# Value weights ahead of the second half of x, and a new order of work, in a kernel of two attentions on eight cores

## The chip, the cores and the metric

The kernel runs on the eight cores of one Trainium2 chip, four on each of two dies. Each core takes its own rows of the input and none waits for another. The metric is device time in microseconds (us) of the slowest core; a run's time is its span, from the first instruction to the last, and what lies around it. The engines of a core are TensorE (matmuls, PE in the rows, its weight loads PEld), VectorE (DVE), ScalarE (ACT), GpSimd (POOL) and SyncE (SP), which issues the transfers.

## The reference

Two cross-attentions follow each other on `x` (4 x 1024 x 256), both against one context of 154 rows; the second has 16 heads of 64, a causal mask, an output projection, a residual and a layer norm. All is float32.

```python
def attention_0(left, right, Wq, Wk, Wv):
    q, k, v = left @ Wq, right @ Wk, right @ Wv
    attn = softmax(q @ k.T * 256 ** -0.5)
    return attn @ v + left

def attention_1(Q, K, V, W_Q, W_K, W_V, W_O, gamma, beta):
    Qh, Kh, Vh = heads(Q @ W_Q), heads(K @ W_K), heads(V @ W_V)
    attn = softmax(Qh @ Kh.T / sqrt(64) + causal_mask)
    x = Q + concat(attn @ Vh) @ W_O
    return layernorm(x) * gamma + beta

y = attention_0(x, ctx, L0_Wq, L0_Wk, L0_Wv)
out = attention_1(y, ctx, ctx, L1_W_Q, L1_W_K, L1_W_V, L1_W_O, gamma, beta)
```

## The kernel before

A core has 512 rows of one batch, in four tiles of 128 (t), and the 16 heads in four groups (g) of four, two pairs to a group; a step s is one group and one tile, 16 in all. The context's 154 rows are a main block of 128 and a tail of 26, padded to 32. To keep float32 precision at TensorE's faster float32 form, operands are split into a high (rounded) part and a low part (whole minus high), and a product is three matmuls: high by high, high by low, low by high. Names with `_hi` and `_lo` are these splits.

The first attention: `keys0` and `mix` fold the query and key weights into the context, `scores0 t` makes the scores of a tile straight from x (two tiles to each half of x), `max0`, `exp0`, `inverse0` and `norm0` are the softmax, `turn0 t` turns its probabilities, `values0_main` and `values0_tail` are the values (they read the context and `wv0_s`), and `y 0`, `y 1` are the output's two halves, to which VectorE adds x (`y_add`); then it is split (`y_hi`, `y_lo`). The second attention: `keys g` (plain float32 products, eight matmuls, line 976), `queries p` for eight pairs (six matmuls, lines 964 and 969), `scores s pair`, softmax on VectorE (`max`, `inverse`), ScalarE (`exp`) and GpSimd (`norm`), `turn s` (the probabilities turned, then copied by `turned_out` on ScalarE or VectorE), `attend_tail`, `attend`, and `project p t`, which adds one pair's part of the output projection for one tile into a bank that `keep t` first fills with y. For the last group, attend is done in halves (`attend_half`). `moments`, `centre`, `deviation`, `rstd` and `result` are the layer norm of the tiles (0, 1), 2 and 3, and each result goes out in a transfer.

Two tables written out by hand (by a planner, outside of the kernel) set the work. `ORDERS` (line 79) is each engine's sequence of jobs; an engine runs its sequence as it stands, one job behind the other, and waits on semaphores for what a job needs. `PLACES` (line 47) gives each product one of eight PSUM banks; `free_bank` (line 979) makes TensorE wait until the bank's user before has been emptied, which `emptied` (line 323) names: for the turned tail `turn0_tail` that is its low part on VectorE (`pt0_lo` at 2), for `scores` the two exponentials of that tile.

All weights and inputs of a core lie in one array, `packed`, in the sequence of `BLOCKS` (line 35). SP issues one transfer for each block, in that sequence, on one queue (line 354): `head` (the first key weights and the context), `wq0`, the two halves of x, `wv0`, and then the second attention's weights, `wk0`, `wq0_cols`, `wk1`, `wv0_cols`, `wv1_cols`, `wq1_cols`, the mask, `wo0`, `wo1` and the norm's factors. The blocks `x0`, `x1` and `wv0` have one size, 512 floats for each of 128 partitions. `scores_first` (line 1027) waits for its half of x at the tiles 0 and 2, `values_first` (line 1014) for `wv0`.

The second attention's weights are rounded and split on the core, a quarter at a time: `wq_hi c`, `wv_hi c`, `wo_hi c` (roundings, on whichever engine lists them) and `wq_lo c`, `wv_lo c`, `wo_lo c` (on GpSimd); `queries p` waits for `wq_lo` p // 2, `values h` for four parts of wv. `keys_twice` and `queries_twice` copy parts to the other half of the partitions.

```python
            def free_bank(*user):
                before = bank_before(user)
                if before and before[0] != "warm":
                    pe.wait_ge(*emptied(before))
...
            def attend_first(m):
                pe.wait_ge(values0_lo, 2)
                free_bank("y", m)
```

Of the kernel before, what the change touches and what calls it, by code (L numbers as in the profile page):

```python
# [34 lines left out]
BLOCKS = (("head", KD * D + KD * JZ), ("wq0", KD * D), ("x0", N), ("x1", N), ("wv0", KD * D), ("wk0", KD * HALF),  # L35
# [13 lines left out]
    ("warm",): "scores0", ("attend", 0): "scores1", ("attend", 1): "job1", ("attend", 2): "job0",  # L49
    ("attend", 3): "scores1", ("attend", 4): "job1", ("attend", 5): "turned_tail",  # L50
    ("attend_half", 6, 0): "turned_main", ("attend_half", 6, 1): "scores0", ("attend_half", 7, 0): "turned_tail",
    ("attend_half", 7, 1): "turned_main", ("keys", 0): "job0", ("keys", 1): "scores0", ("keys", 2): "turned_tail",
    ("keys", 3): "turned_main", ("queries", 0): "scores1", ("queries", 1): "job0", ("queries", 2): "job1",
    ("queries", 3): "scores1", ("queries", 4): "acc0", ("queries", 5): "scores0", ("queries", 6): "job0",
    ("queries", 7): "job1", ("scores", 0, 0): "turned_main", ("scores", 0, 1): "scores0",
    ("scores", 1, 0): "scores1", ("scores", 1, 1): "acc1", ("scores", 10, 0): "turned_tail",
    ("scores", 10, 1): "acc1", ("scores", 11, 0): "scores0", ("scores", 11, 1): "turned_main",
    ("scores", 12, 0): "acc1", ("scores", 12, 1): "job0", ("scores", 13, 0): "job1",
    ("scores", 13, 1): "turned_main", ("scores", 14, 0): "scores0", ("scores", 14, 1): "scores1",
    ("scores", 15, 0): "job0", ("scores", 15, 1): "scores1", ("scores", 2, 0): "turned_tail",  # L60
    ("scores", 2, 1): "job0", ("scores", 3, 0): "scores0", ("scores", 3, 1): "acc0",
    ("scores", 4, 0): "turned_tail", ("scores", 4, 1): "turned_main", ("scores", 5, 0): "scores1",
    ("scores", 5, 1): "job1", ("scores", 6, 0): "turned_main", ("scores", 6, 1): "acc1",
    ("scores", 7, 0): "turned_tail", ("scores", 7, 1): "job0", ("scores", 8, 0): "turned_main",
# [8 lines left out]
    ("values", 1): "turned_tail", ("values0_main",): "turned_tail", ("values0_tail",): "acc0",
    ("values_tail",): "acc1", ("y", 0): "job1", ("y", 1): "scores1",
# [12 lines left out]
        scores 8 1, queries 6, scores 9 0, turn 5, scores 9 1, turn 6, keep 0, keep 1, project 0 1, turn 7,  # L87
        project 1 0, scores 10 0, project 0 0, queries 7, attend_tail 2, scores 10 1, scores 11 0,
        attend_tail 3, scores 11 1, attend 2, attend 3, scores 12 0, turn 8, scores 12 1, turn 9,
        scores 13 0, scores 13 1, project 3 1, turn 10, project 3 0, turn 11, project 2 0, project 1 1,  # L90
# [1231 lines left out]
```

## Time and profile before

| what | value |
|---|---|
| median of the runs shown (2; 87.29 to 87.80) | 87.54 us |
| the profiled execution | 88.03 us |
| its span on the slowest core, core 2 | 86.2 us |
| spans of the eight cores | 84.9 to 86.2 us |
| TensorE busy on core 2 | 80.3 us (93%), 548 matmuls |
| VectorE, ScalarE, GpSimd busy | 65.2, 62.7, 56.5 us |
| read from HBM by a core | 6.01 MB |

Times in the rows count from the start of the core's span. A timeline's row gives start, length, engine, line, operation, what it writes and reads, its shape and count, and in brackets how long the engine had been idle before it and for what. The length of a matmul in a timeline includes its drain, while the next one has begun; the chain of waits counts each matmul from the end of the one before.

### The profile page before, as it was taken

To read this page: it belongs to the slowest core of one execution; us is meant where nothing else is said; L and a number is where in the kernel's file an instruction comes from. 1 tells how busy PE (TensorE), PEld (TensorE's weight loads), DVE (VectorE), ACT (ScalarE), POOL (GpSimd) and SP (SyncE) were. 2 spreads that over 40 slices of the span, in tenths; PEclk is the share of its full clock that TensorE was granted. 3 is DMA by queue.
4 is the path that set the end of the run, shared out by engine and by line. 5 is a ranking of instruction groups with operands and counts; after the bars stand their busy time and mean duration, and the time that the engine had idled before them with its cause. 6 is when DMAs were issued, how large, how long until landed. Compare 5 with 4: busy or idle time off the path is not lost.

```text
span 86.2 us, 1727 instructions; the slowest of 8 cores (84.9 to 86.2 us)
## 1 busy us (share of the span) xinstructions
PE 80.3 (93%) x548; PEld 67.5 (78%) x548; DVE 65.2 (76%) x157; ACT 62.7 (73%) x212; POOL 56.5 (66%) x78
## 2 busy tenths in 40 slices
PE   5999899799999999999999999999999999999910
PEld 5999677686889878898828998839995596997900
DVE  1002557979899999999999998899996593269990
ACT  6011438947499999999999999998796887954110
POOL 4998000998995799999969899597467439400000
PEclk9999999999999999999999999999999999999997
DMA  1899989999400000000000000000000000000321
GB/s 25 290 93 301 306 314 342 298 302 350 176 0 8 0 0 8 0 0 0 0 0 4 0 8 0 0 0 0 4 0 0 0 8 0 0 0 0 115 68 61
DMA packets 2744, 6.63 MB, mean 77 GB/s; under 512 B 304, under 2 KB 944, under 8 KB 2736
## 3 DMA queue, kind: packets, MB, share of 16 engines
q1 hardware_dynamic: 2736, 6.54, 24.4%
q8 instruction: 4, 0.07, 0.3%
q14 instruction: 4, 0.03, 0.1%
HBM read 6.01 MB, written 0.52 MB: 76 GB/s over the span
## 4 chain that ended last, share of the span: by engine, by line
PE 77%; DMA 9%; DVE 8%; issue 2%; SPq 1%
PE acc L952 10%; DMA x_halves<-packed_dram 9%; PE job L964 5%; PE scores L1150 4%; PE scores L964 4%; PE job L1185 3%; PE turned_tail L976 2%; PE job L969 2%; PE turned_main L952 2%; PE scores L969 2%; PE scores L1185 2%; PE turned_tail L952 2%; DVE x_halves L867 2%; DVE yT L882 2%; DVE stats L856 2%
## 5 line engine op out<-in xcount | busy, mean ns | idle before, releaser
L407 POOL TENSOR_TENSOR probs<-exps,inv_sums 128x512 f32<-128x512 f32 (+1 forms) x32 | 21.7, 700 | 7.4 <-DVE inv_sums L813 7.4
L413 POOL TENSOR_TENSOR wq_lo<-wq_raw,wq_hi 128x512 fp32r<-128x512 f32 x4 | 5.1, 1289 | 6.9 <-DVE wq_hi L751 6.9
L590 ACT ACTIVATE exps<-scores,neg_max 128x154 f32<-128x154 f32 x20 | 7.8, 409 | 0.9 <-DVE neg_max L807 0.8
L952 PE MATMUL acc<-wo_hi,cT_hi 128*128 128x256 f32 x24 | 7.5, 315 | 0.0
L952 PE MATMUL acc<-wo_hi,cT_lo 128*128 128x256 f32 x24 | 6.7, 281 | 0.0
L952 PE MATMUL acc<-wo_lo,cT_hi 128*128 128x256 f32 x24 | 6.7, 279 | 0.0
L413 POOL TENSOR_TENSOR wo_lo<-wo_raw,wo_hi 128x512 fp32r<-128x512 f32 x4 | 5.1, 1286 | 1.1 <-DVE wo_hi L756 1.1
L413 POOL TENSOR_TENSOR cT_lo<-pt_main,cT_hi 128x512 fp32r<-128x512 f32 x4 | 5.6, 1396 | 0.0
L952 PEld LDWEIGHTS acc<-wo_hi,cT_hi 128*128 128x128 f32 x24 | 4.5, 189 | 0.8 <-issue 0.8
L1150 PE MATMUL scores<-ident,probs 128*128 128x128 f32 x32 | 4.9, 275 | 0.0
L989 PE MATMUL scores<-yT 128*128 128x128 f32 x16 | 3.8, 431 | 1.1 <-DVE yT L885 1.1
L807 DVE TENSOR_REDUCE neg_max<-scores 128x2 f32<-128x308 f32 x10 | 4.6, 472 | 0.2
L590 ACT ACTIVATE exps<-turned_main,neg_max 128x154 f32<-128x154 f32 x12 | 4.7, 418 | 0.0
L590 ACT ACTIVATE exps<-job,neg_max 128x154 f32<-128x154 f32 x12 | 4.6, 398 | 0.1
L700 DVE TENSOR_SCALAR keys<-turned_main 128x154 f32<-128x154 f32 x1 | 0.3, 317 | 5.8 <-PE turned_main L976 5.8
L952 PEld LDWEIGHTS acc<-wo_lo,cT_hi 128*128 128x128 f32 x24 | 4.6, 190 | 0.0
L952 PEld LDWEIGHTS acc<-wo_hi,cT_lo 128*128 128x128 f32 x24 | 4.5, 188 | 0.0
L590 ACT ACTIVATION_READ_ACCUMULATOR exps<-scores,neg_max 128x1 f32 x20 | 4.5, 225 | 0.0
L989 PEld LDWEIGHTS scores<-yT 128*128 128x128 f32 x16 | 3.5, 330 | 1.1 <-DVE yT L885 1.1
L696 DVE TENSOR_TENSOR pt_tail<-job,pt_tail 64x256 fp32r<-64x256 f32 (+2 forms) x7 | 3.7, 535 | 0.2
L590 ACT ACTIVATE exps<-turned_tail,neg_max 128x154 f32<-128x154 f32 x10 | 3.9, 403 | 0.1
L590 ACT ACTIVATE exps<-acc,neg_max 128x154 f32<-128x154 f32 x10 | 3.9, 409 | 0.0
(315 smaller groups left out, 299.6 us busy)
## 6 DMA issues: line engine op xcount, KB each, us to landing
pt_main<-packed_dram SPq DMA_DIRECT2D x4, 512.0 KB, 11.2
wq_raw<-packed_dram SPq DMA_DIRECT2D x2, 512.0 KB, 11.6
wo_raw<-packed_dram SPq DMA_DIRECT2D x2, 512.0 KB, 14.7
x_halves<-packed_dram SPq DMA_DIRECT2D x2, 256.0 KB, 7.1
out_dram<-yT SPq DMA_DIRECT2D x4, 128.0 KB, 1.7
head<-packed_dram SPq DMA_DIRECT2D x1, 416.0 KB, 3.4
wq_s<-packed_dram SPq DMA_DIRECT2D x1, 256.0 KB, 4.7
wv_s<-packed_dram SPq DMA_DIRECT2D x1, 256.0 KB, 8.0
```

The lines of the kernel that those rows point to most:

```text
L407: last = pool.tensor_tensor(dst, exps[:, s % RING, :, first:first + width], inv_sums[:, t, :].unsqueeze(2).broadcast_to([P, HG, width]), A ...
L413: return pool.tensor_tensor(dst, whole, hi.bitcast(F32), ALU.subtract)
L590: last = act.activation(exps[:, s % RING, h, :], bank_of("scores", s, pair)[:, a * J:(a + 1) * J], ACT.Exp, bias=neg_max[:, t, h:h + 1], a ...
L696: return dve.tensor_tensor(dst, whole, hi.bitcast(F32), ALU.subtract)
L807: dve.tensor_reduce(neg_max[:, t, 2 * pair:2 * pair + 2], two, AX.X, ALU.max, negate=True)\
L856: dve.bn_stats(stats[:, t, :], sums_of(t)).then_inc(stats_ready, 1)
L952: last = pe.matmul(dst, a, b, start=start and k == 0 and m == 0, stop=stop and k == n - 1 and m == 2, skip_group_check=not (start and stop))
L964: pe.matmul(dst, left[k][m], right[k][0], start=k == 0 and m == 0, stop=False, skip_group_check=not stop)
L969: last = pe.matmul(dst, left[k][0], right[k][1], start=False, stop=stop and k == n - 1, skip_group_check=not stop)
L989: pe.matmul(bank_of("warm")[:, 0:P], zeros, zeros, start=True, stop=True)
L1150: last = pe.transpose(bank_of("turn", s)[:, h * P:(h + 1) * P], probs[:, s % RING, h * JM:(h + 1) * JM], ident[:, :])
L1185: last = pe.matmul(rows[a * DK:(a + 1) * DK, :], v_main[:, (HG * g + h) * DK:(HG * g + h + 1) * DK], pt_main[:, g % 2, h, :], start=False, ...
```

## The change

The block `wv0` is moved ahead of `x1` in `BLOCKS` and in SP's issues, and `values0_main` ahead of `scores0 2` in TensorE's order. `PLACES` and all four `ORDERS` are new throughout; no function of the engines is changed. Of the new orders, these parts differ most: `keys 1` stands behind `y 1`; `y 0` lies in `acc1` behind `scores0 1`, and `y 1` in `acc0` behind `turn0_tail`; the rounding of the context goes from ScalarE to GpSimd's first place; ScalarE takes `wq_hi 0` ahead of the turned block and `wo_hi 0`, `wv_hi 3`, `wq_hi 2` ahead of `queries_hi 2` and the first exponentials; `keys_lo 0` and `keys_lo 1` on VectorE stand behind `y_lo`; `wq_hi 3` is GpSimd's sixth job; `values 0`, `turn 0` and `turn 1` come nearer to `scores 4`; and `keep 3` and `project 3 3` come ahead of the last half of attend. ScalarE has ten `turned_out` and VectorE six in both versions. The diff, cut:

```diff
-BLOCKS = (("head", KD * D + KD * JZ), ("wq0", KD * D), ("x0", N), ("x1", N), ("wv0", KD * D), ("wk0", KD * HALF),
+BLOCKS = (("head", KD * D + KD * JZ), ("wq0", KD * D), ("x0", N), ("wv0", KD * D), ("x1", N), ("wk0", KD * HALF),
...
-    ("scores0", 0): "scores0", ("scores0", 1): "job1", ("scores0", 2): "job0", ("scores0", 3): "acc1",
-    ("turn", 9): "scores0", ("turn0_main",): "scores1", ("turn0_tail",): "job1", ("values", 0): "turned_main",
-    ("values_tail",): "acc1", ("y", 0): "job1", ("y", 1): "scores1",
...
+    ("scores", 8, 1): "job1", ("scores", 9, 0): "acc1", ("scores", 9, 1): "scores1", ("scores0", 0): "acc0",
+    ("turn0_main",): "job0", ("turn0_tail",): "acc0", ("values", 0): "acc1", ("values", 1): "scores1",
+    ("values0_main",): "job1", ("values0_tail",): "scores0", ("values_tail",): "scores1", ("y", 0): "acc1",
+    ("y", 1): "acc0",
...
 ORDERS = {
     "tensor": """
-        warm, keys0, mix, scores0 0, scores0 1, scores0 2, values0_main, scores0 3, turn0 0, values0_tail,
-        turn0 1, turn0 2, turn0 3, keys 0, keys 1, y 0, y 1, keys 2, queries 0, queries 1, scores 0 0,
-        queries 2, scores 0 1, scores 1 0, scores 1 1, scores 2 0, scores 2 1, keys 3, scores 3 0,
-        scores 3 1, queries 3, values_tail, values 0, scores 4 0, turn 0, scores 4 1, scores 5 0,
-        queries 4, scores 5 1, turn 1, turn 2, scores 6 0, turn 3, values 1, scores 6 1, queries 5,
-        attend_tail 0, scores 7 0, scores 7 1, attend_tail 1, attend 0, attend 1, scores 8 0, turn 4,
...
-        attend_half 6 0, attend_half 7 0, turn 14, project 0 2, project 4 2, turn 15, project 6 1,
-        project 3 2, project 7 1, project 6 0, attend_half_tail 6 1, project 7 0, attend_half_tail 7 1,
-        attend_half 6 1, attend_half 7 1, keep 3, project 2 3, project 1 3, project 6 2, project 0 3,
-        project 7 2, project 6 3, project 5 3, project 3 3, project 4 3, project 7 3""",
...
+        warm, keys0, mix, scores0 0, scores0 1, values0_main, scores0 2, scores0 3, turn0 0, values0_tail,
+        turn0 1, turn0 2, turn0 3, keys 0, y 0, y 1, keys 1, keys 2, queries 0, queries 1, scores 0 0,
+        queries 2, scores 0 1, scores 1 0, scores 1 1, scores 2 0, scores 2 1, keys 3, queries 3,
+        scores 3 0, scores 3 1, values_tail, turn 0, scores 4 0, values 0, turn 1, queries 4, turn 2,
+        scores 4 1, turn 3, queries 5, scores 5 0, scores 5 1, values 1, attend_tail 0, attend_tail 1,
+        scores 6 0, scores 6 1, attend 0, attend 1, scores 7 0, scores 7 1, turn 4, queries 6, scores 8 0,
...
+        attend_half_tail 7 0, keep 3, attend_half 6 0, attend_half 7 0, turn 15, project 3 3, project 6 1,
+        project 6 0, project 7 1, project 7 0, attend_half_tail 6 1, project 5 2, attend_half_tail 7 1,
+        attend_half 6 1, attend_half 7 1, project 2 3, project 6 2, project 7 2, project 1 3, project 4 3,
+        project 6 3, project 5 3, project 0 3, project 7 3""",
...
     "scalar": """
-        keys0_out, mix_out, exp0 0, exp0 1, exp0 2, exp0 3, ctx_hi, values0_hi, turn0_hi, keys_hi 0,
-        keys_hi 1, y_hi 0, y_hi 1, keys_hi 2, queries_hi 0, queries_hi 1, keys_twice 1, wv_hi 2,
-        queries_hi 2, exp 0 0, exp 0 1, exp 1 0, exp 1 1, keys_hi 3, exp 2 0, queries_hi 3, exp 2 1,
...
+        keys0_out, mix_out, exp0 0, exp0 1, exp0 2, exp0 3, values0_hi, wq_hi 0, turn0_hi, keys_hi 0,
+        y_hi 0, y_hi 1, keys_hi 1, keys_hi 2, queries_hi 0, keys_twice 1, queries_hi 1, wo_hi 0, wv_hi 3,
+        wq_hi 2, queries_hi 2, exp 0 0, exp 0 1, exp 1 0, exp 1 1, keys_hi 3, queries_hi 3, exp 2 0,
...
     "vector": """
-        keys0_out, mix_out, max0 0, max0 1, inverse0 0, norm0 0, inverse0 1, max0 2, norm0 1, inverse0 2,
-        max0 3, norm0 2, inverse0 3, norm0 3, values0_lo, wq_hi 0, wq_hi 1, turn0_lo, keys_lo 0, y_add 0,
-        y_add 1, y_lo 0, y_lo 1, keys_lo 1, queries_lo 0, keys_lo 2, queries_lo 1, max 0 0, max 0 1,
...
+        keys0_out, mix_out, max0 0, inverse0 0, norm0 0, max0 1, max0 2, inverse0 1, max0 3, norm0 1,
+        inverse0 2, inverse0 3, norm0 2, norm0 3, wq_hi 1, values0_lo, turn0_lo, y_add 0, y_add 1, y_lo 0,
+        y_lo 1, keys_lo 0, keys_lo 1, queries_lo 0, keys_lo 2, queries_lo 1, max 0 0, max 0 1, max 1 0,
...
     "gpsimd": """
-        wq_lo 0, wq_lo 1, wv_hi 0, ctx_lo, wv_hi 1, wq_hi 2, wv_lo 0, wq_lo 2, wv_lo 1, wv_hi 3, wv_lo 2,
-        norm 0, queries_twice 2, norm 1, queries_twice 3, wv_lo 3, wq_hi 3, norm 2, norm 3, wo_hi 0,
...
+        ctx_hi, ctx_lo, wq_lo 0, wv_hi 0, wq_lo 1, wq_hi 3, wv_hi 1, wv_lo 0, wo_hi 1, wv_hi 2, wv_lo 1,
+        wq_lo 2, queries_twice 2, norm 0, norm 1, queries_twice 3, wv_lo 2, norm 2, norm 3, wv_lo 3,
...
 
             block_in(head[:, :], "head", head_in)
             block_in(flat(wq0_s[:, :, :]), "wq0", wq0_in)
-            for half in range(2):
-                block_in(flat(x_halves[:, half, :, :]), f"x{half}", xT_in[half])
+            block_in(flat(x_halves[:, 0, :, :]), "x0", xT_in[0])
             block_in(flat(wv0_s[:, :, :]), "wv0", wv0_in)
+            block_in(flat(x_halves[:, 1, :, :]), "x1", xT_in[1])
             block_in(flat(wk_s[0]), "wk0", wk_in[0])
             block_in(flat(wq_raw[0][:, :, :]), "wq0_cols", wq_in[0])
             block_in(flat(wk_s[1]), "wk1", wk_in[1])

```

## Rows read from the trace of the kernel before

**Rows 1.** The head of the page, all eight cores.
```profile
span 86.2 us, 1727 instructions; the slowest of 8 cores (84.9 to 86.2 us)
```

**Rows 2.** Busy time of each engine by stretch, core 2: us, engines, clock, DMA share, GB/s.
```profile
26.00:46.00 20.00, 19.98 (x145) 16.04 (x145) 19.32 (x45) 19.80 (x81) 17.69 (x25) 1.00 0.01 2
```

**Rows 3.** Timeline of TensorE, 9 to 11 us: start, us, engine, line, operation, idle before.
```profile
9.93 0.79 PE L1035 MATMUL job<-mix,x_halves 128*128 128x154 f32 x4 [0.33 <-DMA x_halves<-packed_dram]
...
10.63 1.13 PE L976 MATMUL turned_tail<-wv_s,head 128*128 128x256 f32 x4
```

**Rows 4.** The chain that ended last, ahead of y: start, us, what.
```profile
15.36 1.05 PE scores L976 x8
16.40 0.58 issue
```

**Rows 5.** The same chain through the first two queries.
```profile
20.11 1.13 PE scores L964 x4
21.24 0.72 PE scores L969 x2
21.95 0.92 PE job L964 x4
22.87 0.45 PE job L969 x2
```

**Rows 6.** Timeline at the end, TensorE and VectorE.
```profile
82.02 0.28 PE L952 MATMUL scores<-wo_hi,cT_lo 128*128 128x256 f32 x1
82.34 0.43 DVE L856 BATCH_NORM_STATS2 stats<-scores 128x6 f32<-128x256 f32 x1
```

**Rows 7.** The same chain, landing of x's second half and a later score tile.
```profile
2.12 7.77 DMA x_halves<-packed_dram
...
11.76 0.53 PE acc L1035 x4
```

**Rows 8.** Instructions on the tile wv_s, the first attention's value weights.
```profile
L357 SPq DMA_DIRECT2D wv_s<-packed_dram x1: 432/432/432, 2.6 to 2.6; - x1
...
DMA to landing us min/median/max: 8.0/8.0/8.0
```

**Rows 9.** Timeline of VectorE, 14 to 19 us.
```profile
14.68 0.76 DVE L751 CAST wq_hi<-wq_raw 128x512 fp32r<-128x512 f32 x2
...
16.20 0.68 DVE L696 TENSOR_TENSOR pt_tail<-job,pt_tail 32x512 fp32r<-32x512 f32 x1
...
18.18 0.69 DVE L740 TENSOR_TENSOR yT<-job,x_halves 128x512 f32<-128x512 f32 x1 [0.23 <-PE job L1059]
```

**Rows 10.** Timeline of ScalarE, 14 to 26 us.
```profile
14.34 0.60 ACT L484 ACTIVATE q_last<-scores 128x512 fp32r<-128x512 f32 x1 [0.34 <-PE job L1047]
...
21.99 0.60 ACT L484 ACTIVATE qT_hi<-scores 128x512 fp32r<-128x512 f32 x1 [0.65 <-PE scores L969]
23.36 0.60 ACT L484 ACTIVATE qT_hi<-job 128x512 fp32r<-128x512 f32 x1 [0.77 <-PE job L969]
...
24.96 0.63 ACT L484 ACTIVATE cT_hi<-pt_main 128x512 fp32r<-128x512 f32 x1
...
25.50 0.58 ACT L484 ACTIVATE qT_hi<-job 128x512 fp32r<-128x512 f32 x1
25.97 0.39 ACT L590 ACTIVATE exps<-turned_main,neg_max 128x154 f32<-128x154 f32 x1
```

**Rows 11.** Instructions on the tile wo_raw, the output weights.
```profile
L357 SPq DMA_DIRECT2D wo_raw<-packed_dram x2: 554/632/710, 7.7 to 8.2; - x2
...
DMA to landing us min/median/max: 14.4/14.7/15.1
```

**Rows 12.** Timeline of GpSimd near 20 us.
```profile
19.92 0.94 POOL L418 CAST wq_hi<-wq_raw 128x512 fp32r<-128x512 f32 x1 [0.30 <-DMA wq_raw<-packed_dram]
```

**Rows 13.** The chain near 34 us, two score tiles.
```profile
33.14 0.14 PE turned_tail L1135
...
34.05 0.38 PE turned_main L1135
```

More of the change, by code:

```diff
@@ L48 @@
     ("keys0", 0): "job0", ("keys0", 1): "turned_main", ("mix", 0): "job1", ("mix", 1): "turned_tail",
[L49 to L64, printed above, removed]
@@ L70 @@
-    ("turn", 15): "scores1", ("turn", 2): "scores0", ("turn", 3): "acc1", ("turn", 4): "turned_tail",
-    ("turn", 5): "acc0", ("turn", 6): "scores0", ("turn", 7): "turned_main", ("turn", 8): "job1",
-    ("turn", 9): "scores0", ("turn0_main",): "scores1", ("turn0_tail",): "job1", ("values", 0): "turned_main",
-    ("values", 1): "turned_tail", ("values0_main",): "turned_tail", ("values0_tail",): "acc0",
-    ("values_tail",): "acc1", ("y", 0): "job1", ("y", 1): "scores1",
+    ("warm",): "scores0", ("attend", 0): "job1", ("attend", 1): "acc0", ("attend", 2): "scores1",
@@ new lines @@
+    ("attend", 3): "acc1", ("attend", 4): "scores0", ("attend", 5): "turned_tail",
+    ("attend_half", 6, 0): "turned_tail", ("attend_half", 6, 1): "job1", ("attend_half", 7, 0): "job1",
+    ("attend_half", 7, 1): "scores0", ("keys", 0): "job1", ("keys", 1): "turned_tail", ("keys", 2): "scores0",
+    ("keys", 3): "acc0", ("queries", 0): "acc1", ("queries", 1): "acc0", ("queries", 2): "scores1",
+    ("queries", 3): "turned_main", ("queries", 4): "turned_main", ("queries", 5): "job0",
+    ("queries", 6): "turned_tail", ("queries", 7): "scores0", ("scores", 0, 0): "turned_tail",
@@ new lines @@
+    ("scores", 0, 1): "turned_main", ("scores", 1, 0): "job0", ("scores", 1, 1): "acc1",
+    ("scores", 10, 0): "turned_tail", ("scores", 10, 1): "job1", ("scores", 11, 0): "turned_main",
+    ("scores", 11, 1): "job0", ("scores", 12, 0): "turned_main", ("scores", 12, 1): "acc1",
+    ("scores", 13, 0): "job0", ("scores", 13, 1): "job1", ("scores", 14, 0): "turned_main",
+    ("scores", 14, 1): "scores1", ("scores", 15, 0): "job0", ("scores", 15, 1): "turned_main",
+    ("scores", 2, 0): "job1", ("scores", 2, 1): "scores0", ("scores", 3, 0): "turned_tail",
@@ new lines @@
+    ("scores", 3, 1): "job0", ("scores", 4, 0): "scores0", ("scores", 4, 1): "acc0", ("scores", 5, 0): "scores0",
+    ("scores", 5, 1): "turned_tail", ("scores", 6, 0): "turned_main", ("scores", 6, 1): "acc1",
+    ("scores", 7, 0): "scores0", ("scores", 7, 1): "scores1", ("scores", 8, 0): "turned_main",
+    ("scores", 8, 1): "job1", ("scores", 9, 0): "acc1", ("scores", 9, 1): "scores1", ("scores0", 0): "acc0",
+    ("scores0", 1): "acc1", ("scores0", 2): "scores1", ("scores0", 3): "turned_main", ("tail", 0): "job1",
@@ new lines @@
+    ("tail", 1): "job0", ("tail", 2): "turned_tail", ("tail", 3): "job1", ("tail_last",): "turned_main",
+    ("turn", 0): "acc0", ("turn", 1): "job0", ("turn", 10): "scores1", ("turn", 11): "scores0",
+    ("turn", 12): "scores1", ("turn", 13): "job0", ("turn", 14): "scores1", ("turn", 15): "scores0",
+    ("turn", 2): "turned_tail", ("turn", 3): "acc1", ("turn", 4): "turned_main", ("turn", 5): "acc1",
+    ("turn", 6): "scores0", ("turn", 7): "turned_main", ("turn", 8): "scores0", ("turn", 9): "job1",
@@ L86 @@
-        attend_tail 0, scores 7 0, scores 7 1, attend_tail 1, attend 0, attend 1, scores 8 0, turn 4,
[L87 to L90, printed above, removed]
@@ new lines @@
+        turn 5, keep 0, scores 8 1, keep 1, project 1 1, scores 9 0, turn 6, project 0 0, turn 7,
+        scores 9 1, queries 7, scores 10 0, project 0 1, scores 10 1, project 1 0, scores 11 0,
+        attend_tail 2, attend_tail 3, scores 11 1, attend 2, attend 3, turn 8, scores 12 0, turn 9,
+        project 2 0, scores 12 1, project 3 1, project 2 1, turn 10, scores 13 0, scores 13 1, scores 14 0,
+        turn 11, keep 2, project 3 0, project 2 2, project 1 2, project 3 2, project 0 2, scores 14 1,
@@ new lines @@
+        attend_tail 4, scores 15 0, attend_tail 5, attend 4, attend 5, scores 15 1, turn 12, project 4 1,
+        turn 13, project 5 1, project 4 0, turn 14, project 5 0, attend_half_tail 6 0, project 4 2,
+        attend_half_tail 7 0, keep 3, attend_half 6 0, attend_half 7 0, turn 15, project 3 3, project 6 1,
+        project 6 0, project 7 1, project 7 0, attend_half_tail 6 1, project 5 2, attend_half_tail 7 1,
+        attend_half 6 1, attend_half 7 1, project 2 3, project 6 2, project 7 2, project 1 3, project 4 3,
```

54 lines of the change are left out of this document (23 added, 31 removed).

## The prediction

> **What bounds the kernel now.** I read the page's head first: the slowest of eight cores has a span of 86.2 us and the fastest 84.9 [rows 1], so the latest core counts, here core 2. The profiled execution took 88.03 us, which is 1.83 us around the span, and the runs shown have a median of 87.54; so the sum is made on the profile, and 0.49 is taken off at its end. Then the table of stretches: between 26 and 46 us TensorE is busy 19.98 and ScalarE 19.80 of 20.00 us [rows 2]. Neither has time to spare there, so a lead that only one of them wins ahead of 26 us is lost again at the next bank or exponential that the other has not reached; the smaller of the two leads goes through. Third, the timeline and the chain ahead of 26 us, where TensorE still waits in three places: 0.33 us for x's second half [rows 3], 0.58 ahead of the first product of y [rows 4], and inside the first queries, whose six products last 1.13 + 0.72 = 1.85 us where the next six last 0.92 + 0.45 = 1.37 [rows 5]. Last, the end: TensorE's last matmul starts at 82.02 and lasts 0.28, VectorE's last statistics start at 82.34 [rows 6], 0.04 us later. What follows them is unchanged, so a lead of TensorE arrives in the time if VectorE's closing work moves with it.
>
> **The change, part by part**, on core 2.
>
> *The load.* The two blocks are of one size, so they change places in SP's row and no other block moves. x's second half lands at 2.12 + 7.77 = 9.89 [rows 7], the value weights at 2.6 + 8.0 = 10.6 [rows 8]. Afterwards the weights should land near 9.89 and x near 10.6. TensorE takes its matmuls in order, and the new order asks for the weights at the very place where the old one asked for x, so the wait of 0.33 stays; the last two score tiles and everything behind them are queued behind the waiting product. What goes is smaller: the four products that start at 9.93 hold TensorE for 0.70 us, until 10.63 [rows 3], while four of the same line last 0.53 later on [rows 7]; the 0.17 between is the old wait for the weights. In the new order the value product (1.13 us with its drain [rows 3]) covers the 0.7 us until x lands. I take -0.15. The bounds: -0.50 if both waits go, and +0.70 if the weights land no earlier than they do now.
>
> The Trainium skill (DMA: Bandwidth & Descriptors, section "Queues, rings and completion order") says that transfers issued by one engine need not complete first in, first out, since each is spread over several rings. By the rows these two blocks land in order, 0.7 us apart; by the rule they could land together, near 10.6, and this part would be +0.70 in place of -0.15, which is a rival below.
>
> *The way to y.* Today keys 0 and keys 1 (1.05 us each) fill TensorE until 16.40, and y 0 waits 0.58 until 16.98 [rows 4]. The cause is y 0's bank, job1, which before held the turned tail and is free only when VectorE's low part of that ends, 16.20 + 0.68 = 16.88 [rows 9]. Afterwards y 0 sits in acc1, free since the first softmax, and stands ahead of keys 1. VectorE has one rounding of wq there in place of two (0.76 for both [rows 9], so -0.38); ScalarE gets the other ahead of its copy of the turned block, which today starts at 14.34 after 0.34 idle [rows 10]. With some 0.6 of rounding (0.63 is the nearest row, 24.96) put into 0.34 idle the copy starts some 0.2 later and ends near 15.1. VectorE's two low parts (0.7 each) then end near 16.5, not 16.88. TensorE finishes keys 0 at 15.36, does two products of y 0 (0.23 each, as 0.92 for four [rows 5]), waits 0.1 for the first low part, does one, waits some 0.45 for the second, and ends y 0 at 16.85, y 1 at 17.75, keys 1 at 18.8 and keys 2 at 19.85. Lost are 0.55 in place of 0.58; I take -0.05. The bounds are -0.4 (ScalarE's rounding fits its gap whole) and +0.4 (the whole 0.6 delays the copy).
>
> *The first queries.* y 0 is complete near 16.9 and not 17.9, so VectorE's addition starts near 17.1 in place of 18.18 [rows 9]; with keys_lo 0 moved behind both splits of y, its high and low parts are there near 20.3, ahead of the low products of queries 0 at 20.8. The cover is keys 1, which now stands between y and the queries. The 1.85 - 1.37 = 0.48 goes; if the cover fails it is 0. I take -0.48. TensorE's lead at queries 1 is 0.15 + 0.05 + 0.48 = 0.68 us.
>
> *ScalarE ahead of the first exponential.* Here part of the lead is given back. Today ScalarE goes from 21.99 (queries_hi 0) to the first exponential at 25.97, 3.98 us, with 0.77 idle ahead of queries_hi 1 [rows 10]. The new order moves keys_twice 1 into that idle time and puts three roundings (wo 0, wv 3, wq 2) where one stood (wv 2): two more at 25.50 - 24.96 = 0.54 [rows 10], 1.08 us. From 21.99 - 0.68 = 21.31: 21.31 + 3.98 - 0.77 + 1.08 = 25.60. The lead is 0.37. wo 0 brings a new wait into ScalarE's row, with queries_hi 2 and every exponential queued behind it: that block lands between 7.7 + 14.4 = 22.1 and 8.2 + 15.1 = 23.3 [rows 11], and ScalarE comes to it near 23.4, so it is covered, with little to spare.
>
> *GpSimd.* Rounding wq 3 now stands sixth and waits for its block, which today ends an idle time at 19.92 [rows 12]; the value splits behind it come later, but none is asked for ahead of 30 us, and the context's rounding, now first, fills time in which GpSimd idles. I count 0, with one rounding of 0.94 [rows 12] as the high bound.
>
> *The middle and the end.* From the first exponential on, the numbers of exponentials, of copies of turned blocks (ten on ScalarE, six on VectorE) and of matmuls remain; banks and neighbours are new, and I can't read their cost. The largest stall that the old order shows there is a first product of a score tile that holds the chain 0.38 and not 0.14 [rows 13]; I bound the middle by twice such a stall, 0.5 either way, and take 0. At the end ten projections and keep 3 follow project 7 0 today, nine, project 5 2 among the tails, and one half tail more afterwards: the same within 0.1. Project 6 2 comes second and no longer third after the last attention and may wait 0.1 to 0.3 for its split, while VectorE's chain stays as long as TensorE's. I take +0.05.
>
> **The sum.** The smaller lead, 0.37, less 0.05, is 0.32: 88.03 - 0.32 = 87.71 on the profile, less 0.49 is 87.2 us against the median of 87.54.
>
> **The rivals.**
> *The whole lead comes through.* If the new order has enough for TensorE to do that needs no exponential (values and turns are moved forward), the 0.68 and one old stall of 0.24 go: -0.9, 86.6. For it: most of the middle was laid anew. Against it: ScalarE's 19.80 of 20.00 [rows 2].
> *ScalarE starts its exponentials late: slower.* If TensorE's lead at queries 1 is under 0.31 us, the 1.08 of added roundings outweighs the 0.77 of idle time used, and the first exponential comes after 25.97; a landing of wo 0 after 23.4 adds its lateness one for one. With no lead it is +0.31; with wo 0 later by 0.5, near +0.8. As ScalarE is full afterwards this stays to the end: 87.9 to 88.4, say 88.2. For it: two more copies on the engine that is full next. Against it: its idle 0.65 and 0.77 just ahead [rows 10].
> *The swap does not do what it says.* If the weights land with x near 10.6, the load costs +0.70, the lead is 0.53 - 0.70 = -0.17, the first exponential comes 0.17 + 0.31 = 0.48 late, and with the 0.05 of the end the time is 88.1.
> *Nothing is left.* New stalls in the middle use the lead up: 87.5.
>
> **How the numbers follow.** Forecast 0.42, whole lead 0.20, late exponentials 0.16, swap without effect 0.08, nothing left 0.14. The range reaches from 86.2 (the whole lead and most of the middle's 0.5) to 88.3 (just over the late exponentials' value); beyond it I leave 0.2. A measurement of this kernel can tell about 2% from no change, that is 85.8 and 89.3. Faster than that needs 1.75 us, more than all the waits that I found, 0.33 + 0.17 + 0.58 + 0.48 = 1.56, and through a full ScalarE: 0.04. Slower than that needs late exponentials and new stalls of the middle together: 0.06. Within it: 0.90.
>
> **What would show it.** The first exponential of the second attention on the slowest core near 25.6 shows the sum right, after 26.0 the slower rival. The value product starting where x's scores started, behind a DMA wait on a late core, shows the swap worth little. The first queries should last 1.4 us and not 1.85, and the idle time between y 0's products should be 0.55 in all. The forecast is wrong if the time from the first exponential to TensorE's last matmul changes by more than 0.5 us either way: then the new middle, which I took as neutral, decides.

## The result, and the profile after

The changed kernel takes 96.23 us (95.34 to 97.97, 11 runs) against 87.82 (87.29 to 88.72, 10 runs): a ratio of 1.092, interval 1.087 to 1.097. Here and below, ratios and their intervals are of fast runs alone, medians and ranges of all runs. Forecast were 87.2 us and a range that ended at 88.3. The change makes the kernel 8.4 us slower, and one instruction makes most of that.

The cores first (span, mean granted clock). One of the eight is quick and serves as a control; over this kernel's twelve executions, the profiled one among them, a core is quick twice in 96.

```profile
core 2: 94.7 us, clock 0.964
...
core 6: 84.5 us, clock 0.996
```

Busy time by stretch, core 2 (us, then PE, PEld, DVE, ACT, POOL, the granted clock, DMA share, GB/s). These stretches answer to [rows 2], where TensorE and ScalarE were busy 19.98 and 19.80 of 20 us:

```profile
30.00:35.00 5.00, 5.00 (x57) 4.09 (x56) 4.77 (x11) 4.94 (x22) 5.00 (x8) 1.00 0.01 3
35.00:40.00 5.00, 4.11 (x27) 3.46 (x25) 5.00 (x1) 4.76 (x12) 5.00 (x7) 1.00 0.00 0
40.00:45.00 5.00, 0.30 (x1) 0.30 (x2) 4.86 (x9) 0.92 (x5) 1.10 (x1) 0.92 0.00 0
45.00:50.00 5.00, 5.00 (x14) 4.03 (x14) 3.29 (x6) 2.08 (x7) 0.51 (x1) 0.50 0.00 0
50.00:55.00 5.00, 5.00 (x29) 3.45 (x28) 4.02 (x10) 4.14 (x17) 2.67 (x5) 0.90 0.00 0
```

VectorE is 5.00 of 5.00 busy from 35 to 40 us with one instruction. Its timeline on core 2 names it, and the timeline of GpSimd beside it shows what ran meanwhile (start, us, engine, line, operation, idle before):

```profile
34.13 0.48 DVE L806 TENSOR_REDUCE neg_max<-scores 128x2 f32<-128x308 f32 x1
34.52 6.86 DVE L755 CAST wo_hi<-wo_raw 128x512 fp32r<-128x512 f32 x1
```

```profile
33.60 2.67 POOL L406 TENSOR_TENSOR probs<-exps,inv_sums 128x512 f32<-128x512 f32 x4
36.24 1.27 POOL L412 TENSOR_TENSOR cT_lo<-pt_main,cT_hi 128x512 fp32r<-128x512 f32 x1
37.47 1.29 POOL L412 TENSOR_TENSOR wq_lo<-wq_raw,wq_hi 128x512 fp32r<-128x512 f32 x1
38.71 1.16 POOL L456 CAST cT_hi<-qT_hi 128x512 fp32r<-128x512 f32 x2
39.84 1.26 POOL L412 TENSOR_TENSOR wo_lo<-wo_raw,wo_hi 128x512 fp32r<-128x512 f32 x1
```

This is wo_hi 2, a rounding of 128 x 512 numbers from SBUF to SBUF. In the kernel before it took 0.43 us on each core, near 64 us; there, on core 2:

```profile
64.61 0.43 DVE L756 CAST wo_hi<-wo_raw 128x512 fp32r<-128x512 f32 x1
```

In the changed kernel it starts in the middle of an unbroken run of GpSimd and ends at 41.38, 0.28 after that run's last instruction (39.84 + 1.26 = 41.10). Seven cores have it at 6.85 to 6.95 us. On core 6 it took 0.51 (start 33.02), and the core's span is 84.5. GpSimd did not pause there either: the first of its four norm instructions ended at 33.24, the rounding at 33.53, again 0.29 later, and the second instruction, 0.35 long on core 2, took 0.55.

```profile
33.20 0.55 POOL L406 TENSOR_TENSOR probs<-exps,inv_sums 128x104 f32<-128x104 f32 x1
```

TensorE's timeline on core 2 shows what was behind it: the next score tile needs a bank that a copy of VectorE empties, and that copy stands behind the rounding. The two rows ahead of the wait show the pace at the full clock; the last line is VectorE's copy.

```profile
37.69 0.39 PE L963 MATMUL job<-yT_hi,wq_hi 128*128 128x512 f32 x1
37.92 0.40 PE L963 MATMUL job<-yT_hi,wq_lo 128*128 128x512 f32 x1
...
38.76 0.34 PE L1140 MATMUL scores<-keys_hi,cT_hi 128*128 128x154 f32 x2
44.70 0.62 PE L1134 MATMUL turned_tail<-keys_lo,qT_hi 128*128 128x308 f32 x1 [5.59 <-DVE pt_main L827]
45.12 0.54 PE L1140 MATMUL turned_tail<-keys_hi,cT_lo 128*128 128x154 f32 x2
45.46 0.71 PE L951 MATMUL scores<-cT_hi,ctx_hi 128*128 128x512 f32 x1
45.97 0.63 PE L951 MATMUL scores<-cT_lo,ctx_hi 128*128 128x512 f32 x1
46.40 0.63 PE L951 MATMUL scores<-cT_hi,ctx_lo 128*128 128x512 f32 x1
46.83 0.63 PE L951 MATMUL scores<-cT_hi,ctx_hi 128*128 128x512 f32 x1
```
```profile
43.97 0.68 DVE L827 COPY pt_main<-turned_tail 128x512 f32<-128x512 f32 x1
```

After 5.59 us of idleness the granted clock is 0.50 between 45 and 50 us, the lower of its two levels, and 0.90 in the next five: matmuls of 512 columns start 0.43 apart (45.97, 46.40, 46.83), not 0.23 (37.69, 37.92). That gives up 5 x 0.50 + 5 x 0.10 = 3.0 us of full speed; with the wait it is 8.6, and the span of core 2 grew by 94.7 - 86.2 = 8.5.

A second, smaller wait is early, in the place of [rows 4]. First TensorE, then VectorE, core 2:

```profile
13.19 0.27 PE L1046 MATMUL acc<-ident,probs 128*32 128x128 f32 x1
15.10 1.28 PE L975 MATMUL job<-head,pt_main 128*128 128x154 f32 x8 [1.64 <-DVE v_main_lo L695]
```

```profile
14.20 0.43 DVE L750 CAST wq_hi<-wq_raw 128x512 fp32r<-128x512 f32 x1 [1.28 <-DMA wq_raw<-packed_dram]
14.54 0.41 DVE L695 TENSOR_TENSOR v_main_lo<-job,v_main_hi 128x256 fp32r<-128x256 f32 x1
```

Keys 0 now uses job1, the bank of values0_main; VectorE empties that behind wq_hi 1, and wq_hi 1 waits for the query columns to land. Over the eight cores this wait is 0.27 to 1.64 us, 0.27 on core 6.

### The profile page after: what moved, and what is told of

Same layout as the page of the kernel before. It is cut to its first block, busy times and chain, and to the rows that moved or that the text cites. A ratio compares the mean times of both kernels' runs of the same rounds, so it can differ in the third digit from the quotient of the medians.

```text
span 94.7 us, 1728 instructions; the slowest of 8 cores (84.5 to 94.7 us)
## 1 busy us (share of the span) xinstructions
PE 82.5 (87%) x548; PEld 69.8 (74%) x548; DVE 71.5 (75%) x156; ACT 64.5 (68%) x214; POOL 55.2 (58%) x77
## 4 chain that ended last, share of the span: by engine, by line
PE 56%; ACT 12%; DMA 11%; issue 8%; DVE 7%; SPq 3%
DMA wq_raw<-packed_dram 11%; PE acc L951 9%; ACT exps L589 6%; PE scores L951 6%; PE scores L1149 4%; SPq L356 3%; ACT qT_hi L483 2%; PE scores L1184 2%; PE acc L963 2%; PE acc L1184 2%; DVE v_tail_rest L695 2%; ACT keys_hi L483 2%; PE turned_main L1134 2%; PE job L975 1%; PE turned_main L1140 1%
## 5 line engine op out<-in xcount | busy, mean ns | idle before, releaser
L456 POOL CAST cT_lo<-qT_hi 128x512 fp32r<-128x512 f32 (+1 forms) x4 | 2.3, 611 | 8.4 <-ACT qT_hi L483 8.4
L589 ACT ACTIVATE exps<-job,neg_max 128x154 f32<-128x154 f32 x18 | 7.0, 408 | 0.0
L755 DVE CAST wo_hi<-wo_raw 128x512 fp32r<-128x512 f32 x1 | 6.9, 6857 | 0.0
L1134 PE MATMUL turned_tail<-keys_lo,qT_hi 128*128 128x308 f32 x2 | 0.9, 464 | 5.6 <-DVE pt_main L827 5.6
L589 ACT ACTIVATE exps<-turned_main,neg_max 128x154 f32<-128x154 f32 x14 | 5.4, 396 | 0.4 <-DVE neg_max L806 0.3
L589 ACT ACTIVATE exps<-scores,neg_max 128x154 f32<-128x154 f32 x14 | 5.3, 396 | 0.4 <-DVE neg_max L806 0.4
L806 DVE TENSOR_REDUCE neg_max<-turned_main 128x2 f32<-128x308 f32 x7 | 3.3, 477 | 2.4 <-PE turned_main L1140 2.3
L1134 PEld LDWEIGHTS turned_tail<-keys_lo,qT_hi 128*128 128x128 f32 x2 | 0.5, 237 | 5.9 <-DVE pt_main L827 5.7
L806 DVE TENSOR_REDUCE neg_max<-job 128x2 f32<-128x308 f32 x9 | 4.1, 469 | 0.6 <-PE job L1140 0.5
```

What stands on the lines that cost most here:

```text
L589: last = act.activation(exps[:, s % RING, h, :], bank_of("scores", s, pair)[:, a * J:(a + 1) * J], ACT.Exp, bias=neg_max[:, t, h:h + 1], a ...
L755: dve.tensor_copy(wo_s[0][:, rows, :], wo_raw[:, rows, :]).then_inc(wo_hi[c], 1)
L806: dve.tensor_reduce(neg_max[:, t, 2 * pair:2 * pair + 2], two, AX.X, ALU.max, negate=True)\
L1134: pe.matmul(both, qT[0][:, p % 4, rows], keys[1][:, p, :], start=True, stop=False, skip_group_check=True)
```

## The experiments

My theory: the long rounding is held by GpSimd's work, on whichever core GpSimd does not pause; this makes nearly all of the loss, and the early wait the rest. Rivals: the rounding is slow in itself; the new orders of the middle are bad beside it; the moved load is at fault.

**1. The rounding off VectorE.**
```diff
-  vector: max 4 0, wo_hi 2, values_tail_lo
+  vector: max 4 0, values_tail_lo
-  gpsimd: norm 9, wo_lo 2, norm 10
+  gpsimd: norm 9, wo_hi 2, wo_lo 2, norm 10
```


> The changed kernel with one job moved: the rounding of the output weights' third quarter (wo_hi 2) goes from VectorE, where it took 6.86 us in place of the 0.43 of the kernel before, to GpSimd, just ahead of its low part. Theory 1 (that one VectorE instruction is held while GpSimd works without a pause, and all the rest follows from it): the 5.6 us of TensorE's wait, the stretch at the lower clock and the 6.9 us instruction all go; 86 to 87.5 us, ratio to the kernel before 0.98 to 1.00. Theory 2 (the new banks and orders of the middle keep TensorE waiting, and the long instruction is only where it shows): the wait moves to another instruction, 93 us or more.

Measured: 88.86 us, ratio 1.014 (1.002 to 1.027); spans 85.1 to 87.2. No pause of TensorE near 40 us is left. One moved instruction takes the ratio from 1.092 to 1.014, which is some 7 of the 8.4 us; expected were 0.98 to 1.00, so a part of the loss has another cause. What stays: the early wait (0.27 to 1.61 us on seven cores, 1.61 on core 6), and a granted clock of 0.81 that begins at 20 to 21 us (on two cores at 12) and ends at 28 or 36; between 20 and 36 us the kernel before has 1.00 on every core. TensorE by stretch, core 6:

```profile
12.00:16.00 4.00, 2.38 (x19) 1.00 1.06 320
16.00:20.00 4.00, 4.00 (x26) 1.00 0.96 288
20.00:26.00 6.00, 6.00 (x30) 0.85 0.34 130
26.00:36.00 10.00, 10.00 (x81) 0.81 0.02 3
```

**2. The same rounding as a maximum of a tile with itself**, so that VectorE reads two inputs in SBUF instead of copying one.
```diff
-  dve.tensor_copy(wo_s[0][:, rows, :], wo_raw[:, rows, :])
+  dve.tensor_tensor(wo_s[0][:, rows, :], wo_raw[:, rows, :], wo_raw[:, rows, :], ALU.max)
```


> The changed kernel with wo_hi 2 in the same place on VectorE, but as an elementwise maximum of the block with itself (same data in and out, another form of instruction). Theory 1, in the form that it is the copying form that is held: about 0.7 to 1.7 us for this instruction, 86 to 88.5 us in all. If anything that VectorE reads from and writes to SBUF at that place is held, or if the data or the place is at fault: 6 to 7 us again and 95 to 97 us.

Measured: 96.31 us, ratio 1.092 (1.080 to 1.103). On VectorE's timeline of core 2:
```profile
34.39 6.68 DVE L755 TENSOR_TENSOR wo_hi<-wo_raw 128x512 fp32r<-128x512 f32 x1
```
It is held just as long, 6.60 to 6.85 us on all eight cores. So the hold does not belong to the copying form.

**3. The order before, with this one instruction early.** Only VectorE's order of the old kernel is edited.
```diff
-  vector: inverse 2, inverse 3, max 4 1   ;   tail_lo 2, wo_hi 2, max 14 0
+  vector: inverse 2, inverse 3, wo_hi 2, max 4 1   ;   tail_lo 2, max 14 0
```


> The kernel before with that one rounding moved on VectorE from behind tail_lo 2 (64.6 us) to behind inverse 3 (near 35 us), where GpSimd works without a pause from 28.5 to about 41 us; nothing else is changed, so load, banks and all other orders are the old ones. Theory 1: the rounding takes 4 to 7 us, TensorE waits 3 to 6 us and its clock falls for some us; 92 to 97 us. Theory 2: 0.4 us of VectorE's time, within 1% of the kernel before.

Measured: 92.5 us, ratio 1.054 (1.043 to 1.064). VectorE and GpSimd, core 2:
```profile
34.13 3.86 DVE L756 CAST wo_hi<-wo_raw 128x512 fp32r<-128x512 f32 x1
```
```profile
33.91 0.61 POOL L418 CAST wq_hi<-wq_raw 128x512 fp32r<-128x512 f32 x1
34.48 2.68 POOL L407 TENSOR_TENSOR probs<-exps,inv_sums 128x512 f32<-128x512 f32 x4
37.09 0.61 POOL L423 CAST wo_hi<-wo_raw 128x512 fp32r<-128x512 f32 x1
40.33 1.17 POOL L457 CAST cT_hi<-qT_hi 128x512 fp32r<-128x512 f32 x2 [2.62 <-ACT qT_hi L484]
```
Here GpSimd's run ends at 37.70 and not near 41, and the rounding at 37.99; it takes 3.84 to 3.90 us on all eight cores, just under the expected 4 to 7, and TensorE's wait is 2.64 to 3.05. One moved instruction makes a good order 5% slower, with none of the change's other edits.

**4. GpSimd made to wait for the rounding ahead of norm 3** (changed kernel).
```diff
   pool.wait_ge(inv_ready, s + 1)
+  if s == 3:
+      pool.wait_ge(wo_hi[2], 1)
```


> The changed kernel with the rounding left as and where it is, and one wait added on GpSimd: ahead of norm 3 it waits until that rounding is done, so GpSimd pauses once. Theory 1: VectorE's rounding ends as soon as GpSimd pauses, within 0.4 to 1.7 us of its start, GpSimd loses 0.5 us, and the kernel takes 86.5 to 88.5 us although a wait was added. Theory 2 (place, data or banks): the rounding stays long, and the wait makes it worse, 95 us or more.

Measured: 89.08 us, ratio 1.013 (1.009 to 1.018). The rounding stays on VectorE in its new place and takes 0.42 to 0.80 us on the eight cores. An added wait takes off some 7 us; 88.5 ended the expected range, so a little of the loss is left here too.

**5. The same wait further along, ahead of wq_lo 3.**
```diff
   (gpsimd, wq_lo)
+  if c == 3:
+      pool.wait_ge(wo_hi[2], 1)
```


> The changed kernel with one wait added on GpSimd, ahead of wq_lo 3, for wo_hi 2: GpSimd's unbroken run then has its break after norm 2, norm 3 and wv_lo 3, some 3.7 us ahead of where it ended. Theory (the cast is held until GpSimd pauses, whatever GpSimd runs): on the cores where it was held it starts about 1 us into this run as before, ends within 0.4 us of the end of wv_lo 3, and so takes 3.0 to 3.4 us in place of 6.9; the time comes to between 91.5 and 93.5 us, about halfway from 96.2 to 89.1. Rival (the hold is a length of its own, one GpSimd instruction or a fixed time): it takes 1.3 us or less, or stays at 6.9 us with GpSimd waiting for it, and the time is near 89 or near 96 us.

One run: 91.83 us beside 87.91. VectorE and GpSimd, core 2:
```profile
33.87 3.31 DVE L757 CAST wo_hi<-wo_raw 128x512 fp32r<-128x512 f32 x1
```
```profile
35.61 1.28 POOL L412 TENSOR_TENSOR cT_lo<-pt_main,cT_hi 128x512 fp32r<-128x512 f32 x1
37.32 1.29 POOL L412 TENSOR_TENSOR wq_lo<-wq_raw,wq_hi 128x512 fp32r<-128x512 f32 x1 [0.43 <-DVE wo_hi L757]
```
The rounding ends at 37.18, 0.29 after GpSimd's last instruction ahead of the pause (36.89). Seven cores have 3.28 to 4.02 us. On core 4 it took 0.51, as on core 6 of the changed kernel: there too VectorE came in between GpSimd's first and second norm instruction, 0.29 after the first one's end. On the seven others the hold has no length of its own: it lasts until GpSimd pauses, wherever that is put.

**6. The early wait.** As experiment 1, and wq_hi 1 behind values0_lo, its place in the old order.
```diff
-  vector: norm0 3, wq_hi 1, values0_lo, turn0_lo
+  vector: norm0 3, values0_lo, wq_hi 1, turn0_lo
```


> The changed kernel with two of VectorE's items put elsewhere: wo_hi 2 goes to GpSimd as in the first experiment, and wq_hi 1 goes behind values0_lo again, where it stood before. Theory: what the first experiment left of the loss, 1.4%, comes from the early wait (keys 0 in the bank of values0_main, whose emptying stands behind wq_hi 1, which waits for its columns to land), and from the clock of 0.81 that followed this pause on most cores for 10 to 17 us. Then the pause between 12 and 16 us falls below 0.5 us on each core, the clock from 20 to 36 us is 1.00, and the time is 87.0 to 87.8 us, within 0.6% of the kernel before. Rival: the clock of 0.81 belongs to the new order of the first queries and scores and not to the pause; then the pause goes, the clock stays at 0.81 to 0.87 behind 20 us, and the time stays between 88.4 and 89 us.

Measured: ratio 1.008 (1.003 to 1.012); the clock from 20 to 36 us is 1.00 on every core, and the wait ahead of keys 0 is gone. But the time did not come to 0.6% of the old one, and a wait of 0.55 to 0.91 us ahead of y or within it is left on three cores. Nor does the clock decide between theory and rival: this run was on another chip than experiments 1 to 4, and experiment 5, on this experiment's chip, has the early wait (0.27 to 1.94 us) and 1.00 from 20 to 36 us as well. The interval overlaps that of experiment 1, so what the moved wq_hi 1 is worth by itself is not shown. Three cores start their first query late. Core 2, VectorE, and core 0, ScalarE, show two causes:
```profile
13.99 1.52 DVE L750 CAST wq_hi<-wq_raw 128x512 fp32r<-128x512 f32 x1
15.54 0.69 DVE L695 TENSOR_TENSOR q_last<-job,q_last 128x512 fp32r<-128x512 f32 x1
```
```profile
13.72 0.63 ACT L483 ACTIVATE wq_hi<-wq_raw 128x512 fp32r<-128x512 f32 x1 [1.23 <-DMA wq_raw<-packed_dram]
14.26 0.58 ACT L483 ACTIVATE q_last<-job 128x512 fp32r<-128x512 f32 x1
```
On core 2 wq_hi 1 is held by GpSimd (1.52 us, 0.43 on the other cores); on cores 0 and 6 ScalarE's wq_hi 0 waits for the columns to land. In both the turned probabilities (q_last) are copied behind it, and y needs these.

**7. The moved load alone**, in the kernel before: wv0 ahead of x1, values0_main ahead of scores0 2.
```diff
-  BLOCKS, SP:  x0, x1, wv0          tensor: scores0 2, values0_main
+  BLOCKS, SP:  x0, wv0, x1          tensor: values0_main, scores0 2
```


> The kernel before with the moved load alone: wv0 ahead of x1 in the list of blocks and on SyncE, values0_main ahead of scores0 2 on TensorE, everything else as before. Theory (as in the prediction, -0.15 us): the wait of 0.33 us ahead of scores0 2 goes and nothing else moves, so the ratio is within 0.3% of 1 (87.4 to 87.9 us beside 87.6), and the profile shows no pause of TensorE between 9 and 11 us. Rival: the load's move is itself at fault for what is left of the changed kernel's loss once the long cast is gone (about 1.4%, 88.9 us), because what lands behind it, the query columns above all, lands later: then this kernel is 1% or more slower than the one before and its profile shows the pause between 12 and 16 us and a stretch at the clock of 0.81 behind it.

Measured: ratio 1.010 (1.006 to 1.014). My theory missed by its size and sign; of the rival the size holds, but not the mechanism: there is no stretch of 0.81. Two cores with nearly equal starts (scores0 0 at 8.10 in the kernel before, at 8.15 here, core 0 of both) show it. VectorE here:
```profile
10.85 0.32 DVE L709 TENSOR_REDUCE neg_max<-job 128x1 f32<-128x154 f32 x1 [0.36 <-PE job L1035]
```
In the kernel before the same maximum starts at 10.37:
```profile
10.37 0.30 DVE L709 TENSOR_REDUCE neg_max<-job 128x1 f32<-128x154 f32 x1
```
Scores0 2 stands behind the value product (1.02 us), its softmax comes 0.48 later, and y starts at 16.43 and not 16.01. All cores pay this. Only two cores of the old kernel (2 and 7) had the wait for x of [rows 3] to win back. And core 6 here waits 1.23 us for wv0: a late core waits for the one block as for the other.

**8 to 10. What is left over.** Three kernels built on experiment 6: the old load put back (8); wq_hi 0 and wq_hi 1 both behind turn0 on their engines (9); both edits (10).
```diff
 (8)
-  BLOCKS, SP:  x0, wv0, x1          tensor: values0_main, scores0 2
+  BLOCKS, SP:  x0, x1, wv0          tensor: scores0 2, values0_main
 (9)
-  scalar: values0_hi, wq_hi 0, turn0_hi      vector: values0_lo, wq_hi 1, turn0_lo
+  scalar: values0_hi, turn0_hi, wq_hi 0      vector: values0_lo, turn0_lo, wq_hi 1
```


> The kernel of the sixth experiment (wo_hi 2 on GpSimd, wq_hi 1 behind values0_lo) with the old load again: x1 ahead of wv0 on SyncE and scores0 2 ahead of values0_main on TensorE; all the new orders and banks stay. Theory: the moved load with its moved matmuls costs 0.37 us on a core whose loads land in time (in the load-alone kernel the keys of the first layer began 5.33 us after scores0 0, in the one before 5.05, and y 0.1 us later still), and this is most of what the sixth experiment had left of the loss, 0.8%. Then the ratio comes to between 0.997 and 1.004 (87.6 to 88.3 us beside 87.9). Rival: the loss that is left is made by the two roundings of the query weights, wq_hi 0 on ScalarE and wq_hi 1 on VectorE, that stand ahead of the queries' turned probabilities and wait for columns to land on late cores; then the ratio stays at 1.006 to 1.010.

> The kernel of the sixth experiment (new load) with wq_hi 0 on ScalarE behind turn0_hi and wq_hi 1 on VectorE behind turn0_lo, so that what y needs stands behind no landing. Theory: on the late cores of the sixth experiment (three of eight, whose first query began 11.6 to 12.0 us after scores0 0, against 10.7 to 11.3 on the others) the wait of 0.5 to 0.9 us ahead of y goes, every core has 10.6 to 11.3 us, and the ratio falls from 1.008 to between 1.000 and 1.005. Rival: the first layer's load order alone makes what is left, or the wait moves to the first queries, which need the same roundings; then the ratio stays at 1.006 to 1.010.

> Both of the last two edits in one kernel: the changed kernel's orders and banks with wo_hi 2 on GpSimd, both roundings of the query weights behind turn0, and the old load. If the two prices are separate and are all that is left of the loss, the gain that the prediction saw in the first queries and scores (0.5 us) shows: 87.2 to 87.7 us beside 87.9, ratio 0.992 to 0.998. If the new order of the first queries is worth nothing by itself, the ratio is 0.998 to 1.004. If one of the two edits undoes the other (the roundings, held on VectorE by GpSimd, now delay y itself), it is above 1.004.

Measured: (8) ratio 1.005 (1.002 to 1.009), between the two answers; (9) 1.000 (0.997 to 1.002), as its theory had it; (10) 1.000 (0.996 to 1.004), not the gain. With the roundings out of y's way the loss is gone, and then it makes no difference which load comes first: under the new orders the swap is worth nothing that can be measured. In (8) five cores have wq_hi 1 at 1.51 us and start their first query 11.74 to 11.98 us after scores0 0; the three with 0.43 have 10.90 to 11.22.

Where (9) loses its lead again is on VectorE and GpSimd, core 0:
```profile
17.34 2.37 DVE L695 TENSOR_TENSOR yT_lo<-yT,yT_hi 128x512 fp32r<-128x512 f32 x2
19.64 0.96 DVE L762 SCALAR_TENSOR_TENSOR keys_lo<-job,keys_hi 64x308 fp32r<-64x308 f32 x2
```
```profile
17.43 1.74 POOL L412 TENSOR_TENSOR wq_lo<-wq_raw,wq_hi 128x512 fp32r<-128x512 f32 x1
19.21 0.97 POOL L417 CAST wq_hi<-wq_raw 128x512 fp32r<-128x512 f32 x1
```
Now y's low parts are held (2.37 for two, 1.47 on quiet cores of experiment 6), and GpSimd by them (1.74 and 0.97, where 1.29 and 0.61 are usual). The first scores need the keys behind them.

**11. A pause of GpSimd there**, on top of (9).
```diff
-  gpsimd: wq_lo 0, wv_hi 0, wq_lo 1
+  gpsimd: wq_lo 0, wq_lo 1, wv_hi 0
   (gpsimd, wv_hi)
+  if c == 0:
+      pool.wait_ge(y_lo, 2)
```


> The kernel of the ninth experiment (roundings behind turn0) with GpSimd's wv_hi 0 put behind wq_lo 1 and made to wait for y's second low part. Theory: in the ninth experiment the two subtractions that make y's low parts, each with two inputs in SBUF, ran beside GpSimd's work and were held by it (2.37 us for two in place of 1.48), and the first scores waited for the keys behind them: three matmuls of 0.14 to 0.2 us began 0.2 to 0.4 us apart, so that the third scores began 0.8 us later after the first query than in the sixth. With a pause of GpSimd there the two end by 19.0 us in place of 19.7, the first scores follow without these gaps, and the 0.3 to 0.5 us that the prediction saw in the first queries shows: ratio 0.993 to 0.998. Rival: this lead is given back later, since the first exponentials or GpSimd's parts of the weights come later by as much: ratio 0.998 to 1.003.

Measured: ratio 0.995 (0.991 to 0.9998), within the expected range. The two low parts take 1.95 to 1.98 us. They end near 19.7 on core 0, not by 19.0, so that part missed. It is the lowest ratio of this study, but the interval only just leaves out 1: the lead is small, if it is there.

The whole way in one table, in us from the start of scores0 0 on each core, worked out from the starts of TensorE's and ScalarE's rows; means of the eight cores, in brackets the quickest and the slowest core.

| kernel | to the first query | to the first exponential | to TensorE's last matmul | ratio |
|---|---|---|---|---|
| before | 11.04 (10.80 to 11.73) | 17.07 | 73.10 | 1 |
| changed | 11.02 (10.60 to 11.91) | 16.87 | 80.00 | 1.092 |
| load alone (7) | 11.45 (11.20 to 12.74) | 17.54 | 73.57 | 1.010 |
| 6 | 11.24 (10.67 to 11.98) | 17.08 | 73.15 | 1.008 |
| 9 | 10.68 (10.58 to 11.29) | 17.11 | 73.19 | 1.000 |
| 11 | 10.63 (10.58 to 10.89) | 16.70 | 72.79 | 0.995 |

## Why the prediction was wrong, step by step

**The step that failed is "the middle ... take 0", bounded by 0.5.** It said that the neighbours are new and that their cost can't be read, then bounded the middle by twice the largest stall that TensorE had in the old order [rows 13], and counted instructions by engine without asking which of them come to run beside which. From the first exponential to TensorE's last matmul the changed kernel takes 63.1 us in place of 56.0, the sign of a wrong forecast that the prediction named. wo_hi 2 moved from near 64 us, where GpSimd idled, into GpSimd's densest stretch. There the rounding costs 6.9 us on seven of eight cores, TensorE waits 5.6 and then runs at half clock. Experiments 1, 3, 4 and 5 show this from four sides: away from VectorE, alone in the old order, with GpSimd paused, and with the pause moved. A bound taken from the stalls of an order says nothing of a pair of engines that this order had kept apart.

**The clue was in the rows.** I cited GpSimd's rounding of 0.94 us [rows 12] as "the high bound" of a price. A rounding of the same shape takes 0.60 one line above it in that timeline, at 19.02. The longer one began while VectorE made y's low parts (19.71 to 21.41). A duration half as long again as its twin's was here a sign of two engines in each other's way, and I read it as a spread.

The Trainium skill (SBUF — State Buffer, section "Who interferes with whom") states the rule: a copying instruction of VectorE in a two-port mode, or one with two SBUF inputs beside a GpSimd instruction that reads SBUF, shares a port pair with GpSimd as an exclusive lock, and whoever issues first keeps it for its whole instruction. The trace agrees that both forms are held (6.86 and 6.68 us). Read as a hold by the one instruction that is under way, 1.29 us at most here, the rule fits core 6 alone; the measurement decides, and on the seven other cores it is the whole run of them.

**GpSimd, counted as 0.** Missed by the same step: what it costs is not its own lateness but whom it holds.

**The load, -0.15.** Sized on one core. Core 2 of the profiled execution was one of two that waited for x; the other six had no such wait, and all eight pay for the value product ahead of scores0 2. Alone it is +1.0%, some 0.9 us (0.5 to 1.2), far from -0.15 and about at my upper bound of +0.70; in the table above TensorE's last matmul is 0.47 later. The rival "the swap does not do what it says" named another mechanism, x and the weights landing together; that is not what happened. On all eight cores of the changed kernel the weights land 0.4 to 0.9 us ahead of x's second half, on core 2 at 8.46 and 8.84 us, so the lateness of 9.89 belonged to one execution.

**The way to y, -0.05.** I had keys 0 finish at its old time. Its bank, its emptying behind wq_hi 1 and the landing in front of that were not looked at: 1.64 us on core 2, 0.27 on core 6. The 0.55 of idle time in y 0 is not there: on core 2 its products start 0.23 to 0.34 apart. The part that I did look at was right: the quickest cores reach the first query in 10.60 and not 10.80 us.

**The first queries, -0.48.** The mechanism held and most of the size. On core 2 the first query's first matmul stands 1.48 us ahead of the second query's (20.16 to 21.64), 1.90 in the kernel before (19.89 to 21.79): 0.42. On the other cores it is 0.2 to 0.6. Experiment 11 shows -0.37 at the first exponential and -0.31 at TensorE's last matmul, beside the forecast sum of -0.32. That this fits so well is in part luck: there the first query starts 0.41 earlier, where the sum had 0.15 + 0.05, and it needs three repairs that the change does not have: wo_hi 2 off VectorE, the two roundings of the query weights late, and the pause of GpSimd.

**The first exponential at 25.60.** Core 2 has it at 25.98, since the early wait took the lead there; over all cores it came 0.20 earlier.

**What stays open.** Experiments 1, 2 and 4, all with the new orders and on one chip, have stretches at 0.81 on 22 of 24 cores; the old orders of experiment 3, on the same chip, have none, nor has the changed kernel's own profile. The early wait does not explain them: in experiment 1 cores 4 and 7 have a stretch of 15.2 us after a wait of 0.27, as long as that of core 6 after 1.61, and on core 5 of experiment 4 TensorE was busy only 1.44 us between 12 and 16, and its clock stayed at 1.00. What brings them, and how much of the 1.3 to 1.4% that experiments 1 and 4 leave is the clock and how much the early wait, stays open. So does why VectorE comes in between two of GpSimd's instructions on two cores, core 6 of the changed kernel and core 4 of experiment 5, and not on the seven others of each.

## What to carry to other kernels

When an order moves an SBUF to SBUF rounding, copy or two-input operation of VectorE, look at what GpSimd does at the new place: beside an idle GpSimd it costs its own time, inside an unbroken run it cost what was left of that run on 22 of the 24 cores seen in the changed kernel and experiments 3 and 5, and everything behind it on VectorE with it. If it must stand there, give it to another engine, or let GpSimd wait for it: here one added wait took off some 7 us. And size a wait for a load on all cores, not on the slowest one of a single execution, before putting work ahead of something that every core needs.

## What the runs showed of the hardware that I had not expected

A VectorE instruction of 0.43 us was held for 3.3, 3.9 and 6.9 us, each time until 0.3 us after GpSimd's last back-to-back instruction, and on 22 of 24 cores not in turn with them; on two it came in after the first one. With a gap between two GpSimd instructions it took 0.42 to 0.80. GpSimd is lengthened as well, but by single instructions (1.74 in place of 1.29, 0.97 in place of 0.61, 0.55 in place of 0.35). And an idle TensorE was paid for twice: 5.59 us of waiting were followed by a granted clock of 0.50 in the next five microseconds.
